# First attention's output and the first gates merged into one stage that runs tile by tile

### Which function is being tuned?

```python
lam = exp(sum(lambda_q1 * lambda_k1, -1)) - exp(sum(lambda_q2 * lambda_k2, -1)) + LAMBDA_INIT
attn = softmax(A1, -1) - lam * softmax(A2, -1)        # 16 heads, causal
O = einsum('bhqk,bhkd->bhqd', attn, V)                # 32 values a head
rms = sqrt(mean(O * O, -1, keepdims=True) + EPS)
O = O / rms * rms_scale * (1.0 - LAMBDA_INIT)
x = x + ga * (O.transpose(0, 2, 1, 3).reshape(B, N, H * 2 * dh) @ W_o.T)
h = layernorm(x) * (1 + cb) + sb
scores = softmax(h @ wg, axis=-1)                     # 8 experts
```

### Which lines change?

Weights, lambdas and the RMS scale are loaded at the start of `attention0`, prepared behind its loops, with the gate row of each batch multiplied into `W_o`; the first group of heads is loaded there too. The two stages become one, written out over 32 tiles: in step i every engine works on tiles i to i-5, at the lags that its list names. The squares go to ScalarE, the product with the inverse RMS to GpSimd; on VectorE the inversion of the RMS stands behind the modulation. The final softmax is as before. The old functions' lines are left out below, and so are buffers, semaphores and blank lines.

```diff
@@ attention0, sync
+                if head is None:
+                    load_weights()
+                elif isinstance(head.n, int) and head.n == HEADS - 1:
+                    load_first_group()
...
+            def load_weights():
+                for n, a in enumerate(lambdas):
+                    sp.dma_start(first.lam_in[:, n], a.rearrange("h d -> (h d)").partition_broadcast(P)
+                                 .rearrange("p (h d) -> p h d", h=H)).then_inc(first_in, 16)
+                sp.dma_start(first.w_in[:], woT.rearrange("(k p) n -> p k n", p=P)).then_inc(first_in, 16)
+                for strip in range(P // DV):
+                    sp.dma_start(first.scale[strip * DV:(strip + 1) * DV], rms_scale.rearrange("(d a) -> d a", a=1))\
+                        .then_inc(first_in, 16)
+            def load_first_group():
+                for slot in range(RING_R):
+                    sp.wait_ge(stored[slot], STORES * 16 * (1 + H * Q_TILES // RING_R))
+                sp.dma_start(first.total[:], out_totals(sums, 0, 0)).then_inc(heads_in, 16)
+                sp.dma_start(first.heads[:], out_heads(oT, 0, 0)).then_inc(heads_in, 16)
...
+            sp.wait_ge(heads_in, 32)
@@ attention0, behind the loop of scalar
+            act.wait_ge(lam_prod, 1)
+            act.activation(first.lam_two[:], first.lam_two[:], ACT.Exp).then_inc(lam_exp, 1)
@@ attention0, behind the loop of vector
+            chain = Counted(dve, lam_ok)
+            dve.wait_ge(first_in, 16 * 9)
+            chain.then(dve.tensor_tensor(first.lam_in[:, 0], first.lam_in[:, 0], first.lam_in[:, 1], ALU.mult))
+            chain.then(dve.tensor_tensor(first.lam_in[:, 2], first.lam_in[:, 2], first.lam_in[:, 3], ALU.mult))
+            dve.tensor_reduce(first.lam_two[:, 0], first.lam_in[:, 0], AX.X, ALU.add)
+            dve.tensor_reduce(first.lam_two[:, 1], first.lam_in[:, 2], AX.X, ALU.add).then_inc(lam_prod, 1)
+            chain.then(dve.tensor_scalar(first.w_in[:], first.w_in[:], first.scale[:, 0:1], 1.0 - LAMBDA_INIT,
+                                         ALU.mult, ALU.mult))
+            for b in range(B):
+                dve.tensor_tensor(first.w[:, b], first.w_in[:], core.rows[:, 0, b, GATE_A].unsqueeze(1)
+                                  .broadcast_to([P, DQ // P, D]), ALU.mult)
+            dve.wait_ge(lam_exp, 1)
+            chain.then(dve.tensor_tensor(first.lam[:], first.lam_two[:, 0], first.lam_two[:, 1], ALU.subtract))
+            chain.then(dve.tensor_scalar(first.lam[:], first.lam[:], LAMBDA_INIT, None, ALU.add))
@@ in place of attention0_out and of gates for layer 0
+def out_heads(oT, b, start):
+    return oT[b * H:(b + 1) * H, :, start:start + GROUP].rearrange("(r n) e t -> (n e) r t", n=2)
+def out_totals(sums, b, start):
+    return sums[b * H:(b + 1) * H, :, start:start + GROUP].rearrange("n e t -> (n e) t")
+def out0_gates0(nc, core, first, oT, sums, wg, h_rows, scores):
...
+        RING_H, RING_T = 3, 4
...
+        ps_t = s.ps("ps_t", [P, DQ // P, P])
+        ps_y = s.ps("ps_y", [P, 512])[:, 0:D]
+        ps_x = s.ps("ps_x", [P, 512])[:, 0:D].rearrange("p (k t) -> p k t", k=DC)
+        ps_small = s.ps("ps_small", [P, 512])
+        ps_g = ps_small[:, 0:T * NE].rearrange("p (t e) -> p t e", e=NE)
+        ps_l = ps_small[:, T * NE:T * NE + GT * 2 * H].rearrange("p (j n) -> p j n", j=GT)
@@ sync
+            def load(g):
+                at = g % RING_H
+                if g >= RING_H:
+                    sp.wait_ge(turned_h, (g - RING_H + 1) * GT)
+                    sp.wait_ge(turned_l, g - RING_H + 1)
+                b, start = g // NG, g % NG * GROUP
+                sp.dma_start(total[at][:], out_totals(sums, b, start)).then_inc(loaded[at], 16)
+                sp.dma_start(heads[at][:], out_heads(oT, b, start)).then_inc(loaded[at], 16)
+            def store(t):
+                sp.wait_ge(h_ok, t + 1)
+                sp.dma_start(h_view[:, t, 0:D], h[t % RING_T][:]).then_inc(stored[t % RING_T], 16)
+            load(1)
+            sp.dma_start(wg_sb[:], wg.rearrange("(k p) n -> p k n", p=P)).then_inc(wg_in, 16)
+            for i in range(T + 4):
+                if i % GT == 0 and i // GT + 2 < GROUPS:
+                    load(i // GT + 2)
+                if i >= 4:
+                    store(i - 4)
...
@@ scalar
+            def root(t):
+                act.wait_ge(summed, t + 1)
+                act.activation(rms[t % RING_T][:], rms[t % RING_T][:], ACT.Sqrt, bias=eps[:, 0:1], scale=1.0 / DV)\
+                    .then_inc(root_ok, 1)
+            def copy_o(t):
+                act.wait_ge(turned_o, t + 1)
+                if t >= 2:
+                    act.wait_ge(y_ok, t - 1)
+                act.activation(oT_sb[t % 2][:], ps_t[:], ACT.Copy).then_inc(oT_ok, 1)
+            def deviation(t):
+                act.wait_ge(var_ok, t + 1)
+                act.activation(rstd[t % RING_T][:], mv[t % RING_T][:, 1:2], ACT.Sqrt, bias=eps[:, 0:1])\
+                    .then_inc(std_ok, 1)
+            def copy_x(t):
+                act.wait_ge(turned_x, t + 1)
+                if t >= 2:
+                    act.wait_ge(logits_ok, t - 1)
+                act.activation(hT[t % 2][:], ps_x, ACT.Copy).then_inc(hT_ok, 1)
+            def squares(t):
+                act.wait_ge(sub_ok, t + 1)
+                if t >= 2:
+                    act.wait_ge(summed, t - 1)
+                act.activation(square[t % 2][:], o[t % RING_T][:], ACT.Square).then_inc(square_ok, 1)
+            act.wait_ge(eps_ok, 1)
+            for i in range(T + 5):
+                for lag, work in ((1, root), (2, copy_o), (3, deviation), (4, copy_x), (0, squares)):
+                    if 0 <= i - lag < T:
+                        work(i - lag)
+            act.wait_ge(soft, 1)
+            act.activation(scores[:], scores[:], ACT.Exp).then_inc(exp_ok, 1)
@@ gpsimd
+            def subtract(t):
+                pool.wait_ge(two_ok, t + 1)
+                if t >= RING_T:
+                    pool.wait_ge(turned_o, t - RING_T + 1)
+                pool.tensor_tensor(o[t % RING_T][:], two[t % 2][:, :, 0], two[t % 2][:, :, 1], ALU.subtract)\
+                    .then_inc(sub_ok, 1)
+            def norm(t):
+                pool.wait_ge(rms_ok, t + 1)
+                pool.tensor_tensor(o[t % RING_T][:], o[t % RING_T][:], rms[t % RING_T][:].unsqueeze(2)
+                                   .broadcast_to([P, H, DV]), ALU.mult).then_inc(o_ok, 1)
+            for i in range(T + 1):
+                if i < T:
+                    subtract(i)
+                if i >= 1:
+                    norm(i - 1)
@@ vector
+            def invert(g):
+                dve.wait_ge(turned_l, g + 1)
+                if g >= 2:
+                    dve.wait_ge(two_ok, (g - 1) * GT)
+                dve.reciprocal(recip[g % 2][:].rearrange("p j h a -> p j (h a)"), ps_l).then_inc(inverted, 1)
+                dve.wait_ge(inverted, 2 * g + 1)
+                dve.tensor_tensor(recip[g % 2][:, :, :, 1], recip[g % 2][:, :, :, 1],
+                                  first.lam[:].unsqueeze(1).broadcast_to([P, GT, H]), ALU.mult).then_inc(inverted, 1)
+            def divide(t):
+                dve.wait_ge(inverted, 2 * (t // GT) + 2)
+                dve.wait_ge(turned_h, t + 1)
+                if t >= 2:
+                    dve.wait_ge(sub_ok, t - 1)
+                dve.tensor_tensor(two[t % 2][:].rearrange("p h a d -> p (h a) d"),
+                                  ps_h[t % 2][:].rearrange("p h a d -> p (h a) d"),
+                                  recip[t // GT % 2][:, t % GT].rearrange("p h a -> p (h a)").unsqueeze(2)
                                   .broadcast_to([P, 2 * H, DV]), ALU.mult).then_inc(two_ok, 1)
+            def sum_squares(t):
+                dve.wait_ge(square_ok, t + 1)
+                if t >= RING_T:
+                    dve.wait_ge(o_ok, t - RING_T + 1)
+                dve.tensor_reduce(rms[t % RING_T][:], square[t % 2][:], AX.X, ALU.add).then_inc(summed, 1)
+            def add(t):
+                dve.wait_ge(y_ok, t + 1)
+                dve.tensor_tensor(core.x[:, t], ps_y, core.x[:, t], ALU.add).then_inc(x_ok, 1)
+            def statistics(t):
+                dve.wait_ge(x_ok, t + 1)
+                dve.bn_stats(stats[t % 2][:], core.x[:, t]).then_inc(stats_ok, 1)
+                dve.wait_ge(stats_ok, t + 1)
+                dve.bn_aggr(mv[t % RING_T][:], stats[t % 2][:]).then_inc(var_ok, 1)
+            def centre(t):
+                dve.wait_ge(var_ok, t + 1)
+                if t >= 2:
+                    dve.wait_ge(h_ok, t - 1)
+                dve.scalar_tensor_tensor(scaled[t % 2][:], core.x[:, t], mv[t % RING_T][:, 0:1],
+                                         core.rows[:, 0, t // (T // B), SCALE_B], ALU.subtract, ALU.mult)\
+                    .then_inc(scaled_ok, 1)
+            def invert_rms(t):
+                dve.wait_ge(root_ok, t + 1)
```

(153 more changed lines are left out.)

94 lines of the change are left out of this document (43 added, 51 removed).

### What does the profiler show before the change?

The page is one execution under the profiler, slowest core; times in us unless marked ns, Lnnn a source line. Parts: engine busy times, 40 slices in busy tenths (PEclk is TensorE's granted clock), DMA queues, the critical chain, the costliest instruction groups (busy, mean ns, idle before and its releaser), DMA issues. The chain is left out here.

```text
span 3879.9 us, 84027 instructions
## 1 busy us (share of the span) xinstructions
PE 3364.8 (87%) x27565; PEld 1836.3 (47%) x27567; DVE 2309.8 (60%) x5396; ACT 1639.4 (42%) x3358; POOL 1690.8 (44%) x1101
## 2 busy tenths in 40 slices
PE   7958999999999999999999995753799958985993
PEld 3413444444444444444444435642455536764662
DVE  4567777777777777777777715767311155665103
ACT  2514656565656565656666661110122235321110
POOL 1413656565656565656566673300344440211103
PEclk9968999999999999999999997855799979995996
DMA  5531111111111111111111104110433320002323
GB/s 180 196 108 25 48 39 42 40 39 43 37 43 36 45 34 46 33 48 31 50 32 47 31 10 144 47 45 0 126 82 78 59 58 5 1 6 95 100 92 97
DMA packets 229266, 224.78 MB, mean 58 GB/s; under 512 B 88722, under 2 KB 198547, under 8 KB 222739
## 3 DMA queue, kind: packets, MB, share of 16 engines
q1 hardware_dynamic: 213522, 194.34, 17.0%
q0 software_dynamic: 15360, 25.44, 3.4%
HBM read 138.58 MB, written 80.35 MB: 56 GB/s over the span
## 5 line engine op out<-in xcount | busy, mean ns | idle before, releaser
L669 POOL TENSOR_TENSOR attention_probs<-attention_probs 128x1024 f32<-128x1024 f32 (+2 forms) x640 | 1228.7, 1920 | 878.8 <-PE attention_ps_o L806 878.8
L699 ACT ACTIVATE attention_probs<-attention_ps_s 128x512 f32<-128x512 f32 (+3 forms) x2560 | 1197.3, 538 | 849.5 <-PE attention_ps_s L781 460.6
L729 DVE TENSOR_REDUCE attention_chunk_max<-attention_ps_m 128x1 f32<-128x512 f32 x1536 | 1006.0, 686 | 245.5 <-PE attention_ps_m L827 242.9
L827 PE MATMUL attention_ps_m<-attention_k_stack,attention_q_stack 96*128 96x512 bf16 (+3 forms) x2560 | 880.5, 359 | 46.0 <-DMA attention_v_head<-v_rows 36.8
L777 PE MATMUL attention_ps_s<-attention_q_stack,attention_k_stack 99*128 99x512 bf16 (+3 forms) x2560 | 801.2, 352 | 47.1 <-issue 34.1
L806 PE MATMUL attention_ps_o<-attention_probs,attention_v_head 128*32 128x256 f32 (+1 forms) x9728 | 637.9, 366 | 0.4 <-ACT attention_probs L699 0.4
L725 DVE CUSTOM_DVE_ANT_0 attention_ps_m<-attention_ps_m,attention_mask_wide 128x128 f32<-128x128 f32 (+3 forms) x1024 | 500.4, 498 | 229.2 <-PE attention_ps_m L827 210.5
L827 PEld LDWEIGHTS attention_ps_m<-attention_k_stack,attention_q_stack 96*128 96x128 bf16 x2560 | 244.2, 98 | 462.4 <-DVE attention_chunk_max L729 183.6
L817 PE MATMUL attention_ps_o<-attention_probs,consts 128*32 128x256 f32 (+1 forms) x5120 | 415.0, 360 | 0.4 <-POOL attention_probs L669 0.4
L777 PEld LDWEIGHTS attention_ps_s<-attention_q_stack,attention_k_stack 99*128 99x128 bf16 x2560 | 248.3, 98 | 313.0 <-ACT attention_probs L699 143.6
L806 PEld LDWEIGHTS attention_ps_o<-attention_probs,attention_v_head 128*32 128x32 f32 x9728 | 264.1, 110 | 270.5 <-issue 105.0
(11 more groups left out here) (279 smaller groups left out, 3593.1 us busy)
## 6 DMA issues: line engine op xcount, KB each, us to landing
qk_parts<-project_parts SPq DMA_DIRECT2D x64, 384.0 KB, 3.0
heads_out<-attention_results_sb SPq DMA_DIRECT2D x256, 64.0 KB
out_heads<-heads_out SPq DMA_DIRECT2D x8, 2048.0 KB, 7.9
experts_w<-in_f_w SPq DMA_DIRECT2D x16, 1024.0 KB, 8.4
attention_q_stack<-qk_parts SPq DMA_DIRECT2D x32, 384.0 KB
attention_k_stack<-qk_parts SPq DMA_DIRECT2D x32, 384.0 KB
experts_w<-in_e_w SPq DMA_DIRECT2D x24, 512.0 KB, 4.7
v_rows<-project_v SPq DMA_DIRECT2D x8, 1024.0 KB, 4.0
```

Source lines behind the costliest of these rows:

```text
L669: pool.tensor_tensor(probs[:, to, :, lo:], probs[:, to, :, lo:], probs[:, k % RING_P, :, lo:], ALU.add).then_inc(pair_ok, 1)
L699: act.activation(probs[:, k % RING_P, a, left(k):], ps_s[(2 * k + a) % RING_S][:, left(k):], ACT.Exp, scale=float(DH) ** -0.5).then_inc(pr ...
L729: last = dve.tensor_reduce(to, ps_m[m % RING_M][:, 0:w], AX.X, ALU.max)
L827: pe.matmul(ps_m[m % RING_M][:, 0:w], qs[at][0:STACK, a, jq * P:(jq + 1) * P], ks[at][0:STACK, a, c * GROUP:c * GROUP + w], start=True, st ...
```

### How fast was the old version?

| stretch (us) | what runs | PE busy | DVE busy | ACT busy | POOL busy | PE clock |
|---|---|---|---|---|---|---|
| 2330 to 2370 | end of attention, loads, first group | 12.38 | 17.99 | 2.37 | 9.07 | 0.59 |
| 2370 to 2520 | output of attention, steady | 111.99 | 107.47 | 21.67 | 65.12 | 0.82 |
| 2520 to 2600 | last tiles of it, then the gates | 49.70 | 49.77 | 12.67 | 0.00 | 0.56 |

### What happened to the run time?

Faster: a run takes 2.5% less time than it did.

The changed kernel takes 3783.19 us (median of 4 runs, 3778.55 to 3783.96) against 3877.86 us: a ratio of 0.9754, interval 0.9737 to 0.9771. That is 94.7 us less. The profiled execution has a span of 3781.3 us, 98.6 us under that of before.

A forecast was written before the change was run, and what follows sets the result against it. TensorE, in order, was taken to bound the merged stage at about 5.2 us a step: first division at 2340, 32 steps 166 us, drain and softmax about 14, scores ending near 2520, 73 us earlier; 3805 us predicted, range 3786 to 3836.

The forecast's parts named there:

- TensorE's 5.0 us a tile: Merged output stage: turn 1.04, W_o 1.89, turn back 0.6, turn of h 0.4, logits 0.8, sums' share 0.25 us.
- a pace of 5.2 us: Merged output stage: TensorE, working in order, should set about 5.2 us a step, running nearly level with VectorE.
- The logits: TensorE's work on the logits in each tile of the merged stage, estimated from the earlier timeline at 0.8 us.
- VectorE's 4.5 us a tile: Merged output stage: VectorE's division, add, centring, sum of squares, statistics, modulation, reciprocals and share of inverting the sums: 4.5 us.
- what the groups of four tiles add: VectorE in the merged stage: a quarter of the inversion of the sums, 0.3 us for each tile.
- 32 steps at 5.2 us: Merged output stage after the first division: 32 steps of 5.2 us, 166 us in all.
- The first division: Start of the output stage: put at 2340, 12 us earlier than in the kernel before.
- Drain and softmax: End of the merged stage, after the 32 steps: about 14 us.
- the forecast 2520: End of the softmax: the scores end near 2520, 73 us earlier than before.
- The feared ways to the other side: Merged stage: unhidden handovers among four engines, low TensorE clock, ScalarE table reloads at 1.28 us; over 0.2% slower given 0.04.
- that case, at 7.8 us a step: Merged stage under the feared slowdowns: scores end 12 us later than before, kernel about 3890 us.

### Why was the prediction wrong in its size?

The direction was right (faster), and so was the reason given for the gain: one pipelined pass instead of two, and an earlier start. Wrong was the engine that sets the pace of the new stage, and with it the time of a tile. The forecast was 3805 us with 3786 as the lower bound; the kernel takes 3783.19 us. It gained 94.7 us where 73 were forecast.

**The main cause of the gain.** From the end of the last attention copy to the end of the softmax the work takes 168.2 us instead of 264.4. About half of the gain is the output stage going tile by tile; the rest is the merging with the gates and the early loads. Two runs that put one part back each divide the 94.7 us, if the parts add up:
- Early loads: with the loads and the preparation put back to the head of the stage the kernel took 3796.79 us, so they are worth 13.6 us.
- Merging: with the gates in their old stage behind the output, 3815.92 us, so merging is worth 32.7 us. The gates cost 62.6 us alone, with GpSimd idle and a TensorE clock of 0.55. In the merged stage they add 0.84 us a tile (4.57 instead of 3.73), 27 us.
- The remainder, 94.7 - 13.6 - 32.7 = 48.4 us, is the output stage itself, tile by tile. With the gates in their old stage it could be read directly: 126.7 us from the first division to the last sum, 175.0 before, 48.3 less. The kernel before kept VectorE waiting 35.3 us for the product with W_o and TensorE about 40 us for VectorE in its steady 150 us; its granted clock there was 0.82, in the tile by tile stage 0.96. How much of the 48 us belongs to the shorter waits, how much to the clock, and how much to the 1.1 us a tile that left VectorE (the gating, 417 ns, and the product with the inverse RMS, 686 ns), was not separated.

**The step that failed: TensorE's 5.0 us a tile, and a pace of 5.2 us taken from it.** The prediction had VectorE at 4.5 us and TensorE at 5.0 us a tile, let TensorE set the pace and added 0.2 us for which it had no row. The measured pace is 4.57 us a tile, and VectorE sets it in three steps of four (a step is the time from one division by the sums of exponentials to the next). TensorE's sum was mis-sized twice. The logits were put at 0.8 us, from the old gates, which ran at a clock of 0.53; at the full clock they take 0.51 us. And the lengths of TensorE's rows were added up, although they overlap: in a steady step they add up to 4.51 us, but the step takes 4.06 us with a wait of 0.18 us in it, so TensorE needs at most 3.9 us. The Trainium skill says in "Perfetto Trace Analysis", section "Identifying the Most-Contended Engine", that matmul busy time does not tell how near TensorE is to its limit, since matmuls are pipelined, and that MFU (the matmul work done, as a share of the peak) and the busy share of weight loads are to be read instead. The trace agrees on the busy time: in the steady 123 us TensorE's matmuls and VectorE both show 92% busy, and it was VectorE that set the pace. Weight loads show 78% there; how near that comes to TensorE's limit no run here measured.

**The estimate that would have been right.** VectorE's 4.5 us a tile, in the same prediction, is within 0.1 us of the 4.57 us measured, partly by luck. Its rows for a step were put at 4.2 us and take 4.06, since they overlap a little; what the groups of four tiles add was put at 0.3 us a tile and is 0.5, of which 0.14 us comes of one step in four that takes 4.61 us, which was not in the sum. That VectorE sets the pace is shown by runs: with half of the product with W_o left out, the steady step stayed at 4.05 us and the kernel took 3785.19 us against 3783.19, while TensorE's waits for GpSimd rose from 7.5 to 20.1 us; with VectorE's sum of squares cut from 0.67 to 0.16 us on top of that, the step fell to 3.63 us and the kernel to 3770.53 us. The step of 4.61 us stayed as it was in both: there GpSimd's product with the inverse RMS, TensorE's turns and the extra turn of the sums, one behind the other, take longer than VectorE's rows.

**The terms of the sum.** 32 steps at 5.2 us were 166 us; from the first division to the end of the last it took 140.1 us (2335.77 to 2475.91), 26 us less, the first four steps included, which took 17.2 us (2335.77 to 2353.00) with a wait of 4.2 us for the second group in them. The first division was put at 2340 and came at 2335.77, of which 2.3 us are the earlier end of the attention. Drain and softmax were put at 14 us and took 18.1 us (2475.91 to 2494.04). Together: 26 + 4 - 4 = 26 us, which is what the scores' end at 2494 is ahead of the forecast 2520. The time itself came out 22 us under the forecast.

**The feared ways to the other side did not occur.** The clock was 1.00 through the steady part; ScalarE loaded a table once before the roots and once before the exponentials, at 1.28 us each, and none between roots, squares and copies; the handovers leave VectorE 2.9 us of waits in 123. (The prediction's own sum for that case, at 7.8 us a step, gives 11 us later than before and not 12.)

**The place of the inversion.** Behind the modulation it waits for nobody. Put straight behind the sum of squares, it made VectorE stand still 0.37 us a tile for ScalarE's root; the step rose to 4.52 us and the kernel to 3790.76 us. The order is worth 7.6 us, about as much as the interval of one ratio (0.0017 of 3878 us, or 6.6 us, either way), though the four runs of each lie apart; the longer step in the trace is the firmer evidence.

### What carries over to other kernels?

Where engines work on tiles in step, as here, take TensorE's need from start to start in a dense stretch at the clock that the new stage will have, not from the sum of its rows' lengths or from rows of an idle stage. Then take the engine whose rows follow each other without idle time as the one that sets the step. To test that, remove work that stands in front of no wait: without the 0.48 us of centring the step lost only 0.08 us, since ScalarE's root was running behind it, while 0.5 us less of the sum of squares, which hides nothing, took 0.42 us. Look at every kind of step: where one step in four had extra work on TensorE, it stayed at 4.61 us whatever left VectorE. An instruction that needs another engine's answer belongs behind those that don't: moved ahead of them, the inversion of the RMS cost 7.6 us.

### What did the runs show of the hardware?

- VectorE's rows overlap a little as well: the modulation that starts at 2474.18 and lasts 0.49 us ends at 2474.67, but the inversion behind it starts at 2474.58. The Trainium skill says in "VectorE: DVE Perf Modes", section "The DRAIN you can't avoid", that the next operation does not start until the pipe has emptied, and adds that one that is not held starts earlier. By the rows of a steady step, an operation that needs nothing of the one ahead starts some 0.08 us before its end; one that does starts 0.03 us behind it (statistics 2472.81 for 0.43 us, aggregation at 2473.27) to 0.13 us (inverse deviation 2473.89 for 0.16 us, modulation at 2474.18).
- The granted clock of TensorE was 1.00 over the 123 us in which all engines worked on tiles in step, and 0.55 over the 70 us with the old gates, in which TensorE was busy for 44.94 us and GpSimd idle.
